# A new order for the steps of a software-pipelined Mamba-and-attention body

**Profiler page.** How to read it: one execution, slowest core, us unless ns; L and a number is a source line. 1 busy time by engine, 2 the same in 40 slices (tenths; PEclk the granted TensorE clock), 3 DMA queues, 4 the chain that set the end, 5 groups by cost and what they waited for, 6 DMA issues and landing times.

```text
span 1520.3 us, 25238 instructions
## 1 busy us (share of the span) xinstructions
PE 1370.0 (90%) x8219; PEld 1064.2 (70%) x8219; DVE 1170.1 (77%) x1434; ACT 873.1 (57%) x2126; POOL 22.4 (1%) x20
## 2 busy tenths in 40 slices
PE   3666579999999999999999999999999999999994
PEld 1222257678777687778777687778777688879994
DVE  3598979799887989699877989699877997554221
ACT  1433326675667646665667557665567566556661
POOL 0000000000000000000000000000000000000000
PEclk9587859999999999999999999999999999999995
DMA  3331355364934467165834567165734475336222
GB/s 80 98 105 40 118 120 130 68 151 105 203 58 93 145 146 159 32 158 128 172 66 113 132 147 146 32 158 128 172 70 121 118 161 124 82 63 148 51 50 46
DMA packets 242729, 168.66 MB, mean 111 GB/s; under 512 B 175280, under 2 KB 212384, under 8 KB 242592
## 3 DMA queue, kind: packets, MB, share of 16 engines
q1 hardware_dynamic: 242592, 166.92, 46.6%
HBM read 120.21 MB, written 46.68 MB: 110 GB/s over the span
## 4 chain that ended last, share of the span: by engine, by line
PE 61%; issue 15%; DVE 12%; DMA 5%; ACT 4%; SPq 2%; DVEq 0%; POOL 0%; ACTq 0%; POOLq 0%
PE S L712 11%; PE O L735 10%; PE Y L634 9%; PE PT L721 6%; PE Q L703 5%; PE X L672 5%; PE X L691 4%; PE X L682 4%; DMA xa<-in_L_attn_x 2%; DVE bx L1076 2%; DVE bx L1080 2%; DMA mixed_rows<-V 2%; DVE nmax L1203 2%; SPq L527 1%; PE X L613 1%
## 5 line engine op out<-in xcount | busy, mean ns | idle before, releaser
L904 ACT ACTIVATE Pm<-S,nmax 128x256 f32<-128x256 f32 x512 | 237.1, 471 | 152.4 <-DVE nmax L1203 150.6
L1203 DVE TENSOR_REDUCE nmax<-S 128x2 f32<-128x512 f32 x256 | 174.9, 683 | 184.5 <-PE S L712 183.6
L1080 DVE TENSOR_TENSOR_SCAN bx<-dA,bx 128x1024 f32<-128x1024 f32 x128 | 293.3, 2292 | 14.7 <-ACT dA L843 1.6
L735 PEld LDWEIGHTS O<-v,PTs 128*128 128x128 f32 x2048 | 265.5, 192 | 48.4 <-issue 36.6
L634 PE MATMUL Y<-bx,cst 128*128 128x512 f32 x512 | 259.1, 634 | 31.1 <-DVE bx L1087 31.0
L712 PE MATMUL S<-hT,qs 128*128 128x256 f32 x1024 | 268.2, 385 | 0.0
L735 PE MATMUL O<-v,PTs 128*128 128x64 f32 x2048 | 260.6, 270 | 0.0
L634 PEld LDWEIGHTS Y<-bx,cst 128*128 128x128 f32 x512 | 98.7, 200 | 137.1 <-issue 87.3
L843 ACT ACTIVATE dA<-dt,a_neg 128x510 f32<-128x510 f32 x256 | 168.7, 716 | 39.9 <-DVE bx L1080 35.1
L712 PEld LDWEIGHTS S<-hT,qs 128*128 128x128 f32 x1024 | 177.8, 194 | 14.0
L911 ACT ACTIVATE PTs<-PT 128x512 f32<-128x512 f32 x256 | 153.8, 601 | 54.8 <-PE PT L721 54.6
(11 more groups left out here) (122 smaller groups left out, 1271.3 us busy)
## 6 DMA issues: line engine op xcount, KB each, us to landing
Bb<-bc_rows SPq DMA_DIRECT2D x64, 512.0 KB, 4.4
Cb<-bc_rows SPq DMA_DIRECT2D x64, 512.0 KB, 5.1
mixed_rows<-V SPq DMA_DIRECT2D x64, 256.0 KB, 3.2
v<-mixed_rows SPq DMA_DIRECT2D x64, 256.0 KB, 6.1
attn_rows<-attn SPq DMA_DIRECT2D x64, 256.0 KB, 4.0
A2b<-attn_rows SPq DMA_DIRECT2D x64, 256.0 KB, 5.4
proj_rows<-V SPq DMA_DIRECT2D x32, 256.0 KB, 3.4
P<-proj_rows SPq DMA_DIRECT2D x32, 256.0 KB, 5.2
```

Source lines behind the costliest of these rows:

```text
L735: last = nc.tensor.matmul(O[:, o:o + DH], PTs[:, i % 2, jt, it * P:(it + 1) * P], v[:, s, jt * H + h, :], start=(jt == 0), stop=(jt == 1))
L904: last = nc.scalar.activation(Pm[:, i % 2, it, :], S[i % 2][:, it * L:(it + 1) * L], ACT.Exp, bias=nmax[:, i % 2, it:it + 1], accum_out=ls ...
L1080: nc.vector.tensor_tensor_scan(flat, dA[:, c % 2].rearrange("p j s t -> p (j s t)"), flat, 0.0, ALU.mult, ALU.add).then_inc(s_scan.sem, 1)
L1203: nc.vector.tensor_reduce(nmax[:, i % 2, :], S[i % 2][:, :].rearrange("p (i j) -> p i j", i=2), AX.X, ALU.max, negate=True).then_inc(s_mx. ...
```

**Timings so far.**

- time, median of 3 runs: 1520.81 us (1519.64 to 1524.8)
- profiled execution: 1522.1 us, its span 1520.3 us
- TensorE busy: 1370.0 us (90%)
- VectorE busy: 1170.1 us (77%)
- ScalarE busy: 873.1 us (57%)
- GpSimd busy: 22.4 us (1%)
- DMA: 168.66 MB, 111 GB/s in the mean
- chain of waits, by engine: PE 61%, issue 15%, DVE 12%, DMA 5%, ACT 4%, SyncE queue 2%

**Computes.**

```python
h = layernorm(x) * (1 + ca) + sa
# state-space block: 256 inner channels, 16 states
xc, res = split(h @ W_in)
xs = silu(causal_conv4(xc) + conv_b)
dt_r, Bm, Cm = split(xs @ W_x)
dt = softplus(dt_r @ W_dt + b_dt)
state = exp(dt * A) * state + dt * Bm * xs        # scan over the tokens
y = (sum_n(state * Cm) + xs * D) * silu(res)
x = x + ga * (y @ W_out)
# attention block: 16 heads of 64, 8 experts, best 2 chosen
h = layernorm(x) * (1 + cb) + sb
q, k = h @ Wq, h @ Wk                              # per head
w, sel = top_k(h @ Ws, 2)                          # per token and head
v = sum_k(sigmoid(w_k) * (h @ Wv[sel_k]))
attn = softmax(q k^T / 8) v
sel_o = top_k(h @ Wd, 2)
x = x + gb * sum_heads(sum_{e in sel_o} attn @ Wo[e])
```

**Patch.** The table of places is replaced. What each step computes stays. Beside the table, the DRAM tensor of the B and C rows gets one unused row in front, the load of the second group of B rows waits for `dtx` alone (its place is now ahead of the first group's), and the "values" products now name the waits for `hT2n` and for the loaded weights themselves.

```diff
--- before.py
+++ after.py
@@ -68,7 +68,7 @@
             return Signal(ctx.enter_context(nc.semaphore("s_" + name)), per)
-        bc_dram = nc.dram_tensor("bc_rows", [NP, 2 * NS, TP], F32).ap()
+        bc_dram = nc.dram_tensor("bc_rows", [NP, 2 * NS + 1, TP], F32).ap()
         x1_dram = nc.dram_tensor("x1_rows", [NP, P, NT, DM], F32).ap()
         p_dram = nc.dram_tensor("proj_rows", [NP, 2, P, NT * NE * DH], F32).ap()
         v_dram = nc.dram_tensor("mixed_rows", [NP, 3, P, 32, DH], F32).ap()
@@ -250,151 +250,151 @@
...
-        plan(2.5, ("M2", "residual"), sync=4.5, gpsimd=3.0)
-        plan(4.0, ("M2", "scale"))
-        plan(4.5, ("M2", "transpose"), scalar=5.0)
-        plan(0.5, ("A2a", "attn", 0), sync=3.5)
...
-        plan(4.0, ("A2a", "read", 0))
-        plan(5.0, ("A2a", "spread", 0))
...
+        plan(2.5, ("M2", "residual"), sync=7.5, gpsimd=4.5)
+        plan(4.5, ("M2", "scale"))
+        plan(4.5, ("M2", "transpose"))
+        plan(0.5, ("A2a", "attn", 0), sync=0.0)
...
+        plan(1.0, ("A2a", "read", 0))
+        plan(4.5, ("A2a", "spread", 0))
...
-        plan(12.0, ("A2a", "out", 0))
...
-        plan(6.0, ("A0", "rank", 1))
-        plan(6.5, ("A0", "rank", 2))
-        plan(7.0, ("A0", "rank", 3))
-        plan(7.5, ("A0", "rank", 4))
-        plan(8.0, ("A0", "rank", 5))
-        plan(8.5, ("A0", "rank", 6))
-        plan(10.5, ("A0", "rank", 7))
-        plan(11.0, ("A0", "top2"), scalar=7.0)
-        plan(7.0, ("A0", "values", 0))
+        plan(13.0, ("A2a", "out", 0), sync=9.0)
...
+        plan(7.0, ("A0", "rank", 1))
+        plan(8.0, ("A0", "rank", 2))
+        plan(9.0, ("A0", "rank", 3))
+        plan(9.5, ("A0", "rank", 4))
+        plan(10.0, ("A0", "rank", 5))
+        plan(10.5, ("A0", "rank", 6))
+        plan(11.0, ("A0", "rank", 7))
+        plan(11.0, ("A0", "top2"), scalar=11.5)
+        plan(7.5, ("A0", "values", 0), scalar=8.0)
         plan(7.0, ("A0", "keep", 0))
-        plan(7.0, ("A0", "values", 1), scalar=7.5)
-        plan(7.5, ("A0", "keep", 1))
-        plan(7.5, ("A0", "values", 2), scalar=8.0)
-        plan(9.5, ("A0", "keep", 2))
-        plan(10.0, ("A0", "values", 3), scalar=10.5)
-        plan(11.0, ("A0", "keep", 3))
-        plan(12.0, ("A0", "turn"))
-        plan(11.5, ("A0", "refetch"))
-        plan(12.0, ("A0", "spread", 0))
-        plan(12.5, ("A0", "mix", 0), scalar=13.0)
-        plan(12.5, ("A0", "put", 0))
...
-        plan(13.5, ("A0", "put", 2))
-        plan(13.0, ("A0", "spread", 3))
-        plan(14.0, ("A0", "mix", 3), scalar=14.5)
-        plan(14.5, ("A0", "put", 3))
...
+        plan(8.0, ("A0", "values", 1))
+        plan(7.0, ("A0", "keep", 1))
+        plan(9.5, ("A0", "values", 2), scalar=10.0)
+        plan(7.5, ("A0", "keep", 2))
+        plan(10.0, ("A0", "values", 3))
+        plan(7.5, ("A0", "keep", 3))
+        plan(11.0, ("A0", "turn"))
+        plan(7.5, ("A0", "refetch"))
+        plan(11.5, ("A0", "spread", 0))
+        plan(14.0, ("A0", "mix", 0))
+        plan(9.5, ("A0", "put", 0))
...
+        plan(19.0, ("A0", "put", 2))
+        plan(14.0, ("A0", "spread", 3))
+        plan(15.0, ("A0", "mix", 3))
+        plan(19.5, ("A0", "put", 3))
...
-        plan(19.0, ("A0", "put", 7))
-        plan(15.0, ("A0", "fetch", 0))
-        plan(25.5, ("A0", "fetch", 1))
-        plan(16.0, ("M0", "norm"), sync=17.0, gpsimd=18.0)
-        plan(18.5, ("M0", "scale"))
...
-        plan(16.5, ("A2b", "attn", 1), sync=17.5)
...
+        plan(29.0, ("A0", "put", 7))
+        plan(21.0, ("A0", "fetch", 0))
+        plan(30.5, ("A0", "fetch", 1))
+        plan(15.0, ("M0", "norm"), sync=17.0, gpsimd=14.5)
+        plan(17.0, ("M0", "scale"))
...
+        plan(15.5, ("A2b", "attn", 1), sync=14.0)
...
-        plan(18.0, ("A2b", "store", 1, 3))
-        plan(18.0, ("A2b", "read", 1))
...
-        plan(27.0, ("M0", "xdbl"), sync=26.5)
-        plan(28.5, ("M0", "dt", 0))
-        plan(29.5, ("M0", "dt", 1), scalar=29.0)
...
+        plan(23.0, ("A2b", "store", 1, 3))
+        plan(25.5, ("A2b", "read", 1))
...
+        plan(29.0, ("M0", "xdbl"), scalar=29.5, sync=28.5)
+        plan(30.5, ("M0", "dt", 0))
+        plan(31.5, ("M0", "dt", 1))
         plan(31.5, ("M0", "log"))
-        plan(4.5, ("M1", "chunk", 0), scalar=2.5, sync=1.5)
...
-        plan(7.0, ("M1", "chunk", 2), scalar=5.5, sync=6.5)
...
+        plan(4.5, ("M1", "chunk", 0), scalar=2.0, sync=1.0)
...
+        plan(7.0, ("M1", "chunk", 2), sync=0.5)
...
-        plan(9.5, ("M1", "chunk", 3), scalar=8.0)
-        plan(9.5, ("M1", "times_c", 3))
...
-        plan(10.0, ("M1", "chunk", 4), sync=7.0)
...
+        plan(9.0, ("M1", "chunk", 3), scalar=9.5)
+        plan(10.5, ("M1", "times_c", 3))
...
+        plan(12.5, ("M1", "chunk", 4), scalar=10.5, sync=4.0)
...
-        plan(17.0, ("M1", "chunk", 8), scalar=15.5, sync=13.5)
...
+        plan(18.5, ("M1", "chunk", 8), scalar=16.5, sync=13.5)
...
-        plan(14.5, ("SU", "rows"))
...
+        plan(3.0, ("SU", "rows"))
...
-        plan(17.5, ("SU", "turn", 7), scalar=15.5)
...
+        plan(4.0, ("SU", "turn", 7), scalar=19.0)
...
@@ -464,18 +464,17 @@
                         sp.dma_start(xa[:, :, :], x_pairs[k]).then_inc(s_xa.sem, 16)
                 elif (stage, name) == ("M0", "xdbl"):
                     sp.wait_ge(s_xds.sem, s_xds.at(k, 1))
-                    sp.dma_start(bc_dram[k], xdbl[RK:RK + 2 * NS, :]).then_inc(s_bcw.sem, 16)
+                    sp.dma_start(bc_dram[k, 1:], xdbl[RK:RK + 2 * NS, :]).then_inc(s_bcw.sem, 16)
                 elif (stage, name) == ("M1", "chunk"):
                     if a[0] % 2 == 0:
                         g = a[0] // 2
-                        rows = bc_dram[k, 2 * g:2 * g + 2, :]
-                        if g == 0:
-
+                        rows = bc_dram[k, 1 + 2 * g:3 + 2 * g, :]
+                        if g < 2:
                             sp.wait_ge(s_dtx.sem, s_dtx.at(k, 1))
                         else:
                             sp.wait_ge(s_bm.sem, s_bm.at(k, 2 * (g - 1)))
                         sp.dma_start(Bb[:, g % 2], grow(rows, 0, P)).then_inc(s_bb[g % 2].sem, 16)
-                        rows = bc_dram[k, NS + 2 * g:NS + 2 * g + 2, :]
+                        rows = bc_dram[k, NS + 1 + 2 * g:NS + 3 + 2 * g, :]
                         sp.wait_ge(s_cm.sem, s_cm.at(k, 2 * (g - 1)))
                         sp.dma_start(Cb[:, g % 2], grow(rows, 0, P)).then_inc(s_cb[g % 2].sem, 16)
                 elif (stage, name) == ("M2", "gate"):
@@ -661,6 +660,9 @@
                 elif name == "values":
                     t = a[0]
                     fill(b, s_ps, lag, t + 1)
+                    if isinstance(k, int) and k == 0:
+                        pe.wait_ge(su_act.sem, su_act.at(0, 11))
+                    pe.wait_ge(s_hTn.sem, s_hTn.at(k, 2))
                     nc.tensor.matmul(X[:, :], hT2n[:, t * P:(t + 1) * P], wv_t[:, :], start=True, stop=True).then_inc(s_pp.sem, 1)
                 elif name == "mix":
                     f = a[0]
```

More of the change, by code:

```diff
@@ L252, in build @@
         plan(1.5, ("M2", "project"))
-        plan(2.5, ("M2", "residual"), sync=4.5, gpsimd=3.0)
-        plan(4.0, ("M2", "scale"))
-        plan(4.5, ("M2", "transpose"), scalar=5.0)
-        plan(0.5, ("A2a", "attn", 0), sync=3.5)
-        plan(3.0, ("A2a", "store", 0, 3))
-        plan(4.0, ("A2a", "read", 0))
-        plan(5.0, ("A2a", "spread", 0))
-        plan(6.5, ("A2a", "z", 0, 0), scalar=7.0)
-        plan(7.5, ("A2a", "z", 0, 1), scalar=8.0)
-        plan(8.5, ("A2a", "z", 0, 2), scalar=9.5)
@@ L263, in build @@
-        plan(11.0, ("A2a", "z", 0, 3), scalar=11.5)
-        plan(12.0, ("A2a", "out", 0))
-        plan(5.0, ("A0", "gates", 0))
-        plan(5.5, ("A0", "gates", 1), scalar=6.5)
-        plan(6.0, ("A0", "rank", 1))
-        plan(6.5, ("A0", "rank", 2))
-        plan(7.0, ("A0", "rank", 3))
-        plan(7.5, ("A0", "rank", 4))
-        plan(8.0, ("A0", "rank", 5))
-        plan(8.5, ("A0", "rank", 6))
-        plan(10.5, ("A0", "rank", 7))
-        plan(11.0, ("A0", "top2"), scalar=7.0)
-        plan(7.0, ("A0", "values", 0))
@@ L288, in build @@
[L288 to L292, removed]
-        plan(13.5, ("A0", "put", 2))
-        plan(13.0, ("A0", "spread", 3))
-        plan(14.0, ("A0", "mix", 3), scalar=14.5)
-        plan(14.5, ("A0", "put", 3))
-        plan(14.5, ("A0", "spread", 4))
+        plan(2.5, ("M2", "residual"), sync=7.5, gpsimd=4.5)
+        plan(4.5, ("M2", "scale"))
@@ new lines, in build @@
+        plan(4.5, ("M2", "transpose"))
+        plan(0.5, ("A2a", "attn", 0), sync=0.0)
+        plan(0.5, ("A2a", "store", 0, 3))
+        plan(1.0, ("A2a", "read", 0))
+        plan(4.5, ("A2a", "spread", 0))
+        plan(7.0, ("A2a", "z", 0, 0))
+        plan(7.5, ("A2a", "z", 0, 1))
+        plan(9.0, ("A2a", "z", 0, 2), scalar=9.5)
+        plan(11.0, ("A2a", "z", 0, 3), scalar=11.5)
+        plan(13.0, ("A2a", "out", 0), sync=9.0)
```

(146 more changed lines are left out.)

**Predicted.** TensorE was taken to bound the steady bodies, with 6.5 us idle in each. Net 1 to 2 us less per body, about 10 us over some seven bodies, plus about 3 us in the first, gave 1508 us, range 1480 to 1539.

**Effect.** Change in run time: +1.4%.

The kernel became slower: 1543.88 us in the median of 4 runs (1538.85 to 1547.56) against 1521.33 us for the kernel before, a ratio of 1.0145 with a 95% interval of 1.0115 to 1.0174. The profiled execution took 1544.55 us, its span is 1542.8 us against 1520.3 us.

A forecast was written before the change was run, and what follows sets the result against it.

The forecast's parts named there:

- The wait for xa: Slot 16, load of xa queued ahead of the fetch: VectorE's 5.45 us wait shrinks to 0 to 3, PE regains 2 to 3 per body.
- The ranking: In 1010 to 1015 us PE idles 1.5 us at one block; ranks between chunks were to give 1 to 2 us back.
- The fetches of the mixed values: Before the products with v: fourth mix's copy half a slot later costs 0 to 2 us; second fetch also has little slack.
- The strongest way to the other side: Late fetches and VectorE crowded in slots 13 to 16 hold PE up, 3 us net per body, about 1541 us; slower: 0.32.
- The first bodies: VectorE reaches the first attention with one chunk less done; about 3 us less there.

**Why the prediction was wrong.**

The forecast was 1508 us, from a gain of 1 to 2 us in each body and 3 us in the first ones; measured were 1543.88 us, a ratio of 1.0145 (1.0115 to 1.0174), with about 4.6 us lost in each of the five full bodies.

**The main cause: the first state group's B load stands in the SyncE queue behind the second group's B and C loads and the attention rows' read.** In the profile after, the four issues of that read hold the queue from 1003.81 to 1010.8 us; the load behind them is issued at 1010.99 and not at 1002.5, when all that it waits for was ready, and takes 6.3 us to land, against 4.3 us for such loads in the median; VectorE waits 5.16 us for it, the row maximum behind that chunk comes late, and PE idles 5.17 us. The granted clock is 0.72 in that stretch and 0.71 in the next one, at full work, a mean between its two levels of 1.2 GHz (0.5) and 2.4 GHz (1.0), so part of the price is paid after the wait. With only the read moved behind the first group's loads the kernel took 1509.6 us; with only the second group's loads moved back behind the first's it took 1506.9 us; and the old order with nothing but the new beginning of the queue took 1571.0 us against 1521.5 us. Removing the cause removes the loss in two ways, and adding it to the old kernel brings a larger one. The read alone, put first in the old order, cost little (1526.2 us): the loss needs the read and the second group's loads together ahead of the first B load.

**The step that failed** is the sum itself: it had terms for xa, for the ranking and for the two fetches of the mixed values, but none for the B load at the body's beginning. The change names three places in the SyncE queue there (loads of the second group at 0.5, read and first group's loads at 1.0, in this order), and the prediction looked only at the queue in the middle and at the end. The old trace had the numbers for a warning: 7.4 us from the issue of the first B load (990.70) to the chunk that uses it (998.09), with 4.4 us in the median for such a load to land. That leaves an estimated 3.0 us of slack, which the read's four issues, 2.99 us in the old trace, would have used up; the measured delay of 8.5 us, 7.0 of them in those issues, far exceeds it.

**The wait for xa**, the input that VectorE takes statistics of in slot 16, was to shrink to 0 to 3 us by putting its load ahead of the fetch of v. This was judged rightly, and the wait went away wholly. It was 5.45 us of VectorE before, with some 2.5 us of PE's idle time behind it from 910 to 920 us. In the kernel after the load is issued ahead of the fetch and the statistics follow without a wait:

```profile
900.25 0.38 SPq L464 DMA_DIRECT2D xa<-in_L_attn_x  x1
...
907.80 3.14 SPq L526 DMA_DIRECT2D v<-mixed_rows  x4
...
908.12 0.87 DVE L1001 BATCH_NORM_STATS2 stat<-xa 128x6 f32<-128x128 f32 x4
```

PE is busy in all 12 us from 910 to 922. With the queue mended in either way, the five full bodies took 6.6 to 6.8 us less than before, 1.3 to 1.4 us each, which is within the 1 to 2 us forecast. How much of that the wait for xa gives was not run apart.

**The ranking** of the experts, spread between the state chunks in place of one block, was to give back 1 to 2 us. In its stretch PE idled 2.8 us before (1010 to 1021 us), and these waits were for ScalarE's copies out of the shared bank X, not for VectorE's ranking. Such waits, 1.14 and 0.90 us, are in the body after too, so the step overrated the ranking; its share of the gain was not run apart.

**The fetches of the mixed values** were to come late and cost 0 to 2 us in each body. PE waited for them once in the whole kernel, 1.7 us at 230 us in the first bodies, so in the full bodies this cost was nothing. The strongest way to the other side was given as 1541 us, close to the measured time, but by these late fetches and by a VectorE crowded in slots 13 to 16. Its number agrees by accident, its cause is not the one found.

**The first bodies** were to be 3 us shorter. Up to the load of xb that opens body 2 (286.75 us after, 288.82 us before) the time fell by 2.1 us. The same queue place cost something here too: VectorE's first chunk of all started after 7.2 us of idle time, against 3.5 us before and 3.2 us with the second group's loads moved back, where that load of xb came 6.6 us sooner than before.

The sum without the missing term would have been near: 1508 us was forecast, and the two kernels with the queue mended took 1509.6 and 1506.9 us. Part of that is luck, since the ranking was overrated and a term of the other sign, PE's standstill of some 2 us at each of the loop's three jumps back, was not in the sum either.

On the long issues the Trainium skill, "Perfetto Trace Analysis", section "DMA Instruction — HWDGE (DVE, Sync)", says that the recorded length of an issue is the wait for the descriptor generator, its use, and the pushing of a semaphore, and not the movement of the data. This trace agrees: an issue of a B load is recorded with 0.33 to 0.35 us where the load lands after 4.3 us in the median. And the B load behind the four issues of 7.00 us, recorded from 1003.81, was issued only at 1010.99, so that for this time the queue issued nothing else.

**What to carry to other kernels.**

Ask of every transfer that is moved forward in an in-order queue which transfer now stands behind it, and compare the time from that one's issue to its first use, less its time to land, with the issue time of all that was put in between. Take the issue time of a group of transfers from a place with the same traffic in front of it: in the bodies 2 to 7 the same four issues took 2.9 to 3.1 us with no B or C load just ahead and 6.2 to 7.3 us right behind one of each. When a large reordering comes out slower, undo single places in the queue before giving up the whole, since one line of the table made the difference between 1.5% slower and 0.9% faster here.

**What was not expected of the hardware.**

The issue time of one and the same read (four transfers of 256 KB) varied with the loads just ahead of it: 2.90 us in one body with none directly ahead, 7.00 us right behind one B and one C load of 512 KB each, 8.57 us right behind two of each. Over the bodies 2 to 7 of the three kernels these are 2.9 to 3.1, 6.2 to 7.3 and 8.0 to 10.2 us. The time is not spread evenly: behind the two loads the first two issues took 0.33 us each, the third 4.33 us and the fourth 1.33 us; with none ahead the longest took 1.06 us. A long issue is also on record without them: in the kernel before, at 1315.57, the four took 5.55 us right behind a store and two smaller loads. The runs show what the length goes with, not what makes it.

At the loop's three jumps back PE stood still for 1.7 to 2.3 us each in the kernel after, 1.8 to 2.4 us in the two kernels with one queue place moved, 2.5 to 3.2 us in the two with the step sizes sooner, and at most 0.5 us in the kernel before and in the two that keep its end of the body. The releaser is "issue", none of the waits in the program. At the loop's exit, at 1165 us, where no jump back is taken, PE goes on at once, though four loads of the same kind were issued just before. From 984 to 988 us of the profile after, the transfers of the data queue kept the DMA engines fully busy (a fetch, a store and four loads were issued from 980.6 to 988.2), and not one packet of the instruction queues ended; those came from 988 to 994 us. In the kernel before, no data moved at that edge, and its instruction packets ended between 979 and 984 us, around PE's 0.50 us at 982. Code fetched for the loop's jump behind a burst of data would explain this, but no run took the burst away from the edge, so it stays argued. The Trainium skill, "DMA: Bandwidth & Descriptors", section "Queues, rings and completion order", says that each DMA engine takes turns between the queues that have work for it, a packet at a time; by that rule such a fetch would be slowed by a burst but not shut out. Nothing run here decides it.
